# A two-layer graph network on one core: parts for the nodes stage and four further edits

**Profiler page.** One profiled execution on the slowest core, in us unless ns is written; L12 is line 12 of the kernel. 1 busy time (PEld: TensorE's weight loads), 2 busy tenths in 40 slices (PEclk: granted clock), 3 DMA queues, 4 the chain that ended last, 5 costly groups with the idle time before them and its releaser, 6 DMA issues. The chain is left out here.

```text
span 3622.0 us, 80596 instructions
## 1 busy us (share of the span) xinstructions
PE 2361.1 (65%) x28686; PEld 1969.6 (54%) x28686; DVE 2691.1 (74%) x7882; ACT 818.5 (23%) x2133; POOL 2326.7 (64%) x2318
## 2 busy tenths in 40 slices
PE   4246665555556666555566666568888888888885
PEld 3134444434344444434444545368878887888884
DVE  5347776666667777666777774788988988889996
ACT  1001111101011111110111111234444444444442
POOL 1777777777777777777777750046656665666664
PEclk9867666666667676666666775589999999999998
DMA  3356555555556555555655550034434444444432
GB/s 71 91 142 153 131 129 128 129 128 129 129 136 151 137 129 129 129 128 128 154 141 129 131 133 1 0 116 142 141 130 143 141 142 131 141 141 143 142 135 86
DMA packets 174896, 451.90 MB, mean 125 GB/s; under 512 B 78204, under 2 KB 86172, under 8 KB 156460
## 3 DMA queue, kind: packets, MB, share of 16 engines
q1 hardware_dynamic: 116552, 393.72, 37.5%
q0 software_dynamic: 51712, 53.25, 7.4%
q10 hardware_dynamic: 6372, 1.41, 0.2%
HBM read 383.50 MB, written 64.73 MB: 124 GB/s over the span
## 5 line engine op out<-in xcount | busy, mean ns | idle before, releaser
L406 POOL DMA_INDIRECT gathered<-a_table,block_ids x1612 | 1586.0, 984 | 560.0 <-issue 491.3
L1064 POOL TENSOR_TENSOR messages<-messages 128x476 f32<-128x476 f32 x343 | 336.7, 982 | 564.8 <-DVE messages L1109 564.8
L597 DVE TENSOR_TENSOR messages<-messages 128x256 f32<-128x256 f32 (+1 forms) x441 | 184.3, 418 | 499.6 <-ACT messages L446 487.1
L445 ACT ACTIVATE messages<-before_relu 128x256 f32<-128x256 f32 (+1 forms) x441 | 167.6, 380 | 1529.0 <-PE before_relu L505 1526.9
L505 PE MATMUL before_relu<-rows_of_a,identity_f 128*128 128x256 f32 (+1 forms) x882 | 322.9, 454 | 258.8 <-DMA rows_of_a<-a_rows_by_edge 258.8
L988 PE MATMUL kv_up<-qkv_parts,gathers 128*128 128x128 bf16 x7203 | 461.5, 220 | 0.0
L1067 POOL TENSOR_TENSOR messages<-messages 128x476 f32<-128x476 f32 x343 | 398.9, 1163 | 62.1 <-POOL messages L1064 62.1
L988 PEld LDWEIGHTS kv_up<-qkv_parts,gathers 128*128 128x128 bf16 x7203 | 410.7, 98 | 0.0
L1025 ACT COPY scatter<-scatter_turned 128x896 bf16<-128x896 bf16 x343 | 310.9, 907 | 365.0 <-PE scatter_turned L975 365.0
L1084 DVE TENSOR_SCALAR gathers<-id_rows_spread,iota_part_from 128x1792 bf16<-128x1792 bf16 x343 | 384.8, 1122 | 4.6 <-DMA id_rows_spread<-id_rows 4.6
L997 PE MATMUL sums<-messages,scatter 128*128 128x204 bf16 x2401 | 278.1, 254 | 166.3 <-POOL messages L1067 166.3
(11 more groups left out here) (176 smaller groups left out, 3610.2 us busy)
## 6 DMA issues: line engine op xcount, KB each, us to landing
id_rows_spread<-id_rows SPq DMA_DIRECT2D x343, 448.0 KB, 3.6
edges_turned<-edge SPq DMA_DIRECT2D x196, 560.0 KB
rows_of_a<-a_rows_by_edge SPq DMA_DIRECT2D x49, 1120.0 KB
a_rows_by_edge<-gathered SPq DMA_DIRECT2D x44, 1120.0 KB, 4.3
gathered<-a_table,block_ids POOLq DMA_INDIRECT x1612
qkv_table<-qkv_parts SPq DMA_DIRECT2D x50, 144.0 KB, 3.5
a_rows_by_edge<-gathered SPq DMA_DIRECT2D x4, 576.0 KB, 2.8
a_table<-a_rows SPq DMA_DIRECT2D x13, 128.0 KB, 2.0
```

The source lines that it names most:

```text
L406: pool.indirect_dma_start(GB[s][:, k * F:k * F + F], None, atable, bass.IndirectOffsetOnAxis(block_ids[s][:, k:k + 1], 0)).then_inc(s_gb[s ...
L1064: pool.tensor_tensor(m[:, :, 1, :], m[:, :, 0, :], top[:, :, 0, :], ALU.subtract).then_inc(s_r1, 1)
```

**Timings so far.**

| | before |
|---|---|
| time, median of 3 runs | 3619.94 us (3618.9 to 3623.67) |
| profiled execution, its own time | 3623.79 us |
| its span in the profile | 3622.0 us |
| VectorE (DVE) busy | 2691.1 us, 74% |
| TensorE (PE) busy | 2361.1 us, 65% |
| GpSimd (POOL) busy | 2326.7 us, 64% |
| ScalarE (ACT) busy | 818.5 us, 23% |

**Reference program.**

```python
def _L0_gnn_ref(node_feat, edge_feat, src, dst, W1, b1, W2, b2, gamma, beta):
    z = jnp.concatenate([node_feat[src], edge_feat], axis=-1)
    m = jax.nn.relu(z @ W1 + b1) @ W2 + b2
    msum = jax.ops.segment_sum(m, dst, num_segments=n_nodes)
    deg = jax.ops.segment_sum(jnp.ones((dst.shape[0],), m.dtype), dst, num_segments=n_nodes)
    x = msum / jnp.maximum(deg, 1.0)[:, None] + node_feat
    return gamma * (x - mean(x)) * jax.lax.rsqrt(var(x) + 1e-5) + beta

def _L1_gnn_ref(embeds, rows, cols, qTrans, kTrans, vTrans):
    q, k, v = embeds[rows] @ qTrans, embeds[cols] @ kTrans, embeds[cols] @ vTrans   # four heads of 16
    expAtt = jnp.exp(jnp.clip(jnp.einsum('ehd,ehd->eh', q, k), -10.0, 10.0))
    att = expAtt / (jax.ops.segment_sum(expAtt, rows, n_nodes)[rows] + 1e-08)
    return jax.ops.segment_sum((att[:, :, None] * v).reshape(-1, 64), rows, n_nodes)

h = jnp.maximum(_layernorm(x), 0.0)
x = x + _L0_gnn_ref(h, edge_attr_32, src, dst, ...)
h = jnp.maximum(_layernorm(x), 0.0)
x = x + _L1_gnn_ref(h, src, dst, ...)
```

**Patch.**

`prepare` and `nodes` work on four parts of 12, 12, 12 and 13 tiles; in `nodes` the normalisation of a part stands between the subtractions for q, k and v of the part before, and ScalarE makes the float32 copy of q, k and v. `prepare` counts the sampled ids first and loads the first two blocks of ids. In `layer0` one-hots, places and rank one-hots have two buffers each, and the placing matmuls of a window stand in one piece among the rank matmuls of the next. The loop of `layer1` is written out. `finish` divides and stores in four parts.

```diff
+PARTS = [(0, 12), (12, 24), (24, 36), (36, NT)]
-PAIR = 12 * PER
+PAIR = 2 * PER
...
 def prepare
+            for c, (a, e) in enumerate(PARTS):
+                whole = min(e, NT - 1)
+                sp.dma_start(t["x"][:, a:whole, :], x[a * P:whole * P, :].rearrange("(t p) f -> p t f", p=P)).then_inc(s_x[c], 16)
+                if c == 0:
+                    sp.dma_start(si[:, :], sampled).then_inc(s_s, 16)
...
+            for m in range(2):
+                sp.dma_start(t["block_ids"][m][:, :], src[P * WT * m:P * WT * (m + 1)].rearrange("(p k) -> p k", k=WT)).then_inc(t["ids_in"][m], 16)
...
-            v.wait_ge(s_x, 32)
-            layer_norm(v, link, t["x"], t["h"], sq, st, s_h, s_sqrt, 1)
...
+            for c, (a, e) in enumerate(PARTS):
+                v.wait_ge(s_x[c], 32 if e == NT else 16)
+                layer_norm(v, link, t["x"], t["h"], sq, st, s_h, s_sqrt, c + 1, a, e)
...
 def layer0
-        OH = sb("bin_onehots", [P, WT, NT], BF16)
+        OH = [sb(f"bin_onehots{n}", [P, WT, NT], BF16) for n in range(2)]
...
                 for c in range(NC):
                     a, m = at_chunk[c], RC[c]
+                    if c == 2 and not first:
+                        placing(n - 1, 1 - s)
...
                 for g in range(NGR):
                     sums(n, s, half, g)
                     if g:
-                        placing(n, g - 1)
                         add(n, g - 1)
-                placing(n, NGR - 1)
                 add(n, NGR - 1)
...
-            def onehots(n):
-                if not (isinstance(n, int) and n == 0):
-                    v.wait_ge(s_pl, n)
+            def onehots(n, s):
+                if not (isinstance(n, int) and n < 2):
+                    v.wait_ge(s_pl, n - 1)
...
 def nodes, TensorE
+            def qkv(c):
+                pe.wait_ge(s_h, 9 * (c + 1))
+                for g in pairs[c]:
+                    turn_h(g)
+                    if g > pairs[c][0]:
+                        project(g - 1)
+                project(pairs[c][-1])
...
 def nodes, ScalarE
+                    act.copy(t["qkv"][:, 2 * q:2 * q + n, 0, :], up)
+                    act.copy(qkvf[:, 2 * q:2 * q + n, :], up).then_inc(s_hi, 1)
...
 def nodes, VectorE
-                    v.tensor_copy(qkvf[:, 2 * g:2 * g + m, :], pq[g % 2][:, 0:m * 3 * F].rearrange("p (t f) -> p t f", t=m))
...
+            def norms(c, before):
+                a, e = PARTS[c]
+                flat = lambda s: s.rearrange("p (a f) -> p a f", a=1).to_broadcast([P, e - a, F])
+                centre(c, y, y, lambda k: before(k))
+                scale(c, 0, y)
+                before(2)
+                link(v.tensor_tensor(y[:, a:e, :], y[:, a:e, :], flat(t["gb"][:, 0, :]), ALU.mult))
+                link(v.tensor_tensor(y[:, a:e, :], y[:, a:e, :], flat(t["gb"][:, 1, :]), ALU.add))
+                before(3)
+                link(v.tensor_tensor(t["x"][:, a:e, :], t["x"][:, a:e, :], y[:, a:e, :], ALU.add))
+                centre(c, t["x"], t["h"], lambda k: before(4) if k else None)
+                scale(c, 1, t["h"])
+                v.tensor_scalar(t["h"][:, a:e, :], t["h"][:, a:e, :], 0.0, None, ALU.max).then_inc(s_h, 1)
+                before(5)
...
+            average(0)
+            norms(0, lambda k: None)
+            for c in range(1, len(PARTS)):
+                first = pairs[c - 1][0]
+
+                def pair_before(k):
+                    rest_of(first + k)
+                    if k:
+                        low_of(first + k - 1)
+
+                average(c)
+                norms(c, pair_before)
+                low_of(first + 5)
...
 def layer1, on TensorE, ScalarE, GpSimd and VectorE
-            with pe.Fori(0, TURNS) as o:
+            for o in range(TURNS):
...
 def finish
+            for c, (a, e) in enumerate(PARTS):
+                whole = min(e, NT - 1)
+                sp.wait_ge(s_done, c + 1)
+                sp.dma_start(out[a * P:whole * P, :].rearrange("(t p) f -> p t f", p=P), t["x"][:, a:whole, :]).then_inc(s_o, 16)
```

More of the change, by code:

```diff
@@ L41 @@
 MW = F + 2
-assert sum(RC) == WT and NT % 2 == 1 and sum(BLOCKS) == ET
+assert sum(RC) == WT and NT % 2 == 1 and [e for a, e in PARTS[:-1]] == [3 * QT, 6 * QT, 9 * QT] and BLOCKS[1] == WT and sum(BLOCKS) == ET
 def last_block(n):
@@ L117, in gnn @@
         t["sum"] = t["out"][:, :, 0:MW]
-        prepare(nc, t, x, sampled, w1, b1, w2, b2, gamma, beta, wq, wk, wv, atable)
+        t["block_ids"] = [sb(f"block_ids{n}", [P, WT], I32) for n in range(2)]
+        t["ids_in"] = [keep.enter_context(nc.semaphore(f"block_ids_in{n}")) for n in range(2)]
+        prepare(nc, t, x, src, sampled, w1, b1, w2, b2, gamma, beta, wq, wk, wv, atable)
         layer0(nc, t, src, dst, edge, atable, a_rows, id_rows)
@@ L142, in _, with prepare @@
             sp.wait_ge(s, 16)
-def prepare(nc, t, x, sampled, w1, b1, w2, b2, gamma, beta, wq, wk, wv, atable):
+def prepare(nc, t, x, src, sampled, w1, b1, w2, b2, gamma, beta, wq, wk, wv, atable):
     with ExitStack() as ctx:
@@ L255, in _ @@
             pe.wait_ge(s_c, 1)
-            pe.wait_ge(s_h, 5)
+            pe.wait_ge(s_b, 1)
+            pe.matmul(pc[:, :], t["ones"][:, 0:1], below[:, :], start=True, stop=True).then_inc(s_pc, 1)
             pe.wait_ge(s_w, 16 * 13)
             for g in range(NA + 1):
+                if g in (0, 3, 6, 9):
+                    pe.wait_ge(s_h, 5 * (g // 3 + 1))
                 if g < NA:
@@ L272, in _, with layer_norm @@
                     last.then_inc(s_pa, 1)
[L273 to L285, removed]
+def layer_norm(v, link, x, y, sq, st, s_h, s_sqrt, roots, a=0, e=NT):
+    full = [P, e - a, F]
+    b = lambda c: c.rearrange("p (t a) -> p t a", a=1).to_broadcast(full)
+    link(v.tensor_reduce(st[:, 0, a:e], x[:, a:e, :], AX.X, ALU.add))
+    link(v.tensor_scalar(st[:, 0, a:e], st[:, 0, a:e], 1.0 / F, None, ALU.mult))
+    link(v.tensor_tensor(y[:, a:e, :], x[:, a:e, :], b(st[:, 0, a:e]), ALU.subtract))
+    link(v.tensor_tensor(sq[:, a:e, :], y[:, a:e, :], y[:, a:e, :], ALU.mult))
+    v.tensor_reduce(st[:, 1, a:e], sq[:, a:e, :], AX.X, ALU.add).then_inc(s_h, 4)
     v.wait_ge(s_sqrt, roots)
-    link(v.reciprocal(st[:, 0, :], st[:, 2, :]))
-    link(v.tensor_tensor(y[:, 0:NT, :], y[:, 0:NT, :], b(st[:, 0, :]), ALU.mult))
+    link(v.reciprocal(st[:, 0, a:e], st[:, 2, a:e]))
+    link(v.tensor_tensor(y[:, a:e, :], y[:, a:e, :], b(st[:, 0, a:e]), ALU.mult))
 def tiles(g):
@@ L302, in layer0 @@
         eT = [sb(f"edges_turned{n}", [P, WIN]) for n in range(2)]
-        block_ids = [sb(f"block_ids{n}", [P, WT], I32) for n in range(2)]
+        block_ids, s_bi = t["block_ids"], t["ids_in"]
         GB = [sb(f"gathered{n}", [P, WT * F]) for n in range(2)]
@@ L314, in layer0 @@
         bins = sb("bin_of", [P, WT], BF16)
-        OH = sb("bin_onehots", [P, WT, NT], BF16)
-        OHv = sb("bin_places", [P, WT, 2, NT], BF16)
+        OH = [sb(f"bin_onehots{n}", [P, WT, NT], BF16) for n in range(2)]
+        OHv = [sb(f"bin_places{n}", [P, WT, 2, NT], BF16) for n in range(2)]
         low = sb("lowest", [P, WT])
@@ L320, in layer0 @@
         rank = sb("rank", [P, WT])
-        RK = sb("rank_onehots", [P, WT, P], BF16)
+        RK = [sb(f"rank_onehots{n}", [P, WT, P], BF16) for n in range(2)]
         cnt = sb("earlier_tiles", [WT, NT], BF16)
@@ L334, in layer0 @@
         s_et = [sem(f"edges_in{n}") for n in range(2)]
-        s_bi = [sem(f"block_ids_in{n}") for n in range(2)]
         s_gb = [sem(f"block_gathered{n}") for n in range(2)]
@@ L449, in window @@
                 counts(n)
+                if not (isinstance(n, int) and n == 0):
+                    placed(n - 1)
+                if isinstance(n, int) and n == NT - 1:
+                    placed(n)
                 for g in range(NGR):
                     relu(n, s, g)
-                placed(n)
             for n in range(3):
                 window(n, n % 2)
-            with act.Fori(0, (NT - 3) // 2) as o:
+            with act.Fori(0, (NT - 5) // 2) as o:
                 window(o * 2 + 3, 1)
                 window(o * 2 + 4, 0)
+            for n in range(NT - 2, NT):
+                window(n, n % 2)
             act.wait_ge(s_pl_out, 32 * NT)
@@ L468, in bring @@
                 for k in range(WT):
-                    last = pe.matmul(pcnt[:, :], later[:, WT - 1 - k:2 * WT - 1 - k], OH[:, k, :], start=(k == 0), stop=(k == WT - 1))
+                    last = pe.matmul(pcnt[:, :], later[:, WT - 1 - k:2 * WT - 1 - k], OH[s][:, k, :], start=(k == 0), stop=(k == WT - 1))
                 last.then_inc(s_cnt, 1)
@@ L482, in bring, with placing @@
                     last.then_inc(s_rk, 1)
-            def placing(n, g):
-                if g == 0:
-                    pe.wait_ge(s_rdy, n + 1)
-                    if not (isinstance(n, int) and n == 0):
[L488 to L493, removed]
+            def placing(n, s):
+                pe.wait_ge(s_rdy, n + 1)
```

(246 more changed lines are left out.)

75 lines of the change are left out of this document (22 added, 53 removed).

**Forecast.** The prediction took GpSimd's chain of row gathers to bound the first layer. Savings of 16 + 19 + 28 + 3 + 4 = 70 us gave 3,550 us, with 3,515 to 3,588 in 8 of 10 cases.

**Effect.** New time over old: 1.023, so slower.

The changed kernel takes 3716.34 us (median of three runs, 3675.49 to 3720.98) against 3619.94 us before (3618.9 to 3623.67): the ratio is 1.023, 95% interval 1.0119 to 1.0342. It is slower, by 1.2% to 3.4% as far as these runs tell, where 70 us less was forecast.

What follows compares the result with a forecast made beforehand.

Steps and rivals of the forecast that it cites:

- The gathers set the pace of the first layer: First layer: GpSimd's chain of 1,612 row gathers, not a compute engine, sets the pace and ends near 2,148 us.
- what shortens a window in its middle comes back as waiting for gathered rows: First layer's windows: time saved mid-window returns as waiting for gathered rows, since the diff leaves the gather chain unchanged.
- only the two ends of the gather chain can give time: First layer: only the gather chain's start, 16 us, and its end, 19 us, can give time.
- The gathers start 16 us earlier: Start of first layer: four-part normalising, early id counting and ids already loaded give 16 us; first turn near 20 us.
- The last windows follow the gathers more closely: End of first layer: placing matmuls out of the split groups let the last windows follow the gathers closely, 19 us.
- The nodes stage is 28 us shorter: Nodes stage: three serial steps overlapped become VectorE's sum plus some 24 us of waits, 123 us, 28 us less.
- The second layer written out gives 3 us: Second layer: unrolling its loop was taken as 3 us less.
- Storing in parts gives 4 us: Output stage: storing the output in parts was taken as 4 us less.
- The strongest way to slower: Second layer: straight-line code waits for instructions, 0.4 us in each of 343 units, 137 us, 3,687 us; chance of slower 0.05.

**Why the prediction was wrong.**

The main cause: `prepare` in four parts puts 26 more VectorE instructions ahead of the first layer's window loop, whose body of 292 instructions has not changed in length. From its new place the loop waits for instructions at two points of every turn, 296.6 us in 22 turns, where the kernel before waited 3.5 us at the first and at the second not at all. The last window ends at 2331.88 us; with 32 further small instructions (memsets of one element) ahead of the loop it ends at 2185.93 us, and the kernel takes 3570.38 us instead of 3716.34. With 26 memsets put ahead of the loop in the kernel before, that one takes 3822.3 us instead of 3623.22. So the same gaps can be taken out of the changed kernel and put into the old one, with nothing else touched. That it is instructions that come late shows in the DMA queue that carries them: in each of the 44 gaps one of its packets moves, and the waiting operation starts 1.2 to 2.4 us after it. The 296.6 us of gaps cost 146 us at the end, because part of them lies where the windows would have waited for gathered rows: TensorE's waits for these are 63.7 us here, and 355.0 us with the 32 instructions.

The Trainium skill (Runtime: NRT & Kernel Launch, Instruction fetch mechanics) says that most engines (TensorE holds more) hold two blocks of 256 instructions, filled in order, and that a taken branch to a target outside them waits for a transfer. By that, as an estimate: if the second gap, about 16 instructions into the body, is a block's end, the body has 16 in one block, 256 in the next and 20 in a third; 26 places earlier it fits two with a few to spare, 8 places later it still needs three, 32 later two. The kernel before, the changed one and the three with 32, 26 and 8 memsets all agree with it: two gaps a turn where the count gives three blocks, none where it gives two.

Point by point, each with the step of the forecast that it tests:

- The gathers set the pace of the first layer, what shortens a window in its middle comes back as waiting for gathered rows, and only the two ends of the gather chain can give time. This is the step that failed: it held the windows to be shorter, never longer, and so had no term for a window that is held up. In the changed kernel the two windows of a turn took 51.8 and 38.7 us on average, 45.2 us each, while before, with the gathers as the bound, a window came every 42.0 us; so the windows became the bound, and a gather once waited 46.93 us for ids. With the gaps taken out (32 instructions more) a window again comes every 42.0 us, and the gathers end at 2,130 us, 18 us earlier than before: there the step holds.
- The gathers start 16 us earlier: right, 17.2 (70.95 to 53.79 us). TensorE turned the first rows at 17.11 us instead of 33.03, where about 20 was forecast.
- The last windows follow the gathers more closely, 19 us: mis-sized even without the gaps. With them taken out, the last sums were kept 20.0 us earlier than before, of which the earlier start of the gathers accounts for 17.2; the rest is about 3. The last window began 12.8 us behind the last gather there, against 18.8 before, but took 4 us longer: the last two windows took 39.0 and 43.2 us, against 40.8 and 39.1. A window that waits for nothing took 38.6 us instead of about 40, so taking the placing matmuls out of the groups is worth 1.5 us a window and not 2.5, and the last window has to place its own edges ahead of its first group: its first split waited 6.12 us.
- The nodes stage is 28 us shorter: 12.0 (153.98 to 141.93 us). The forecast's own terms, 152.4 less 123, give 29. VectorE's busy time was sized well, 102.25 us against the 99 of the sum; the waits were 40 us and not 24. Two of the three overlapped parts begin with 5.8 us in which VectorE waits for the first q, k and v of the part before. TensorE's granted clock is 0.50 throughout, its 1.2 GHz level, as before.
- The second layer written out gives 3 us: 16.8 (1206.2 to 1189.4 us from its first gather matrix to its last message product), and 17.6 in the kernel with 32 instructions more. Before, TensorE waited 12.7 us at four points and VectorE 7.7 us at two with "issue" as the cause; written out, these waits are gone.
- Storing in parts gives 4 us: 3.0 (18.8 to 15.8 us).
- The strongest way to slower is that the straight-line second layer waits for instructions, 3,687 us at an assumed 0.4 us a unit. The cost was named and its place was wrong: the code that was written out ran without such waits, and the loop that stayed a loop paid them.

Sizes aside, the terms sum to a gain: with the loop back in a good place the kernel takes 3570.38 us, 53 us under the kernel before (3623.22), where 70 was forecast. That the sum comes this near owes something to luck, since 16 us too few from the nodes stage and 16 too few from the end of the gathers are partly made up by 14 too many from the second layer. What the forecast lacked is a term for where unchanged code comes to stand.

Open in part is what sets the length of a gap. In the changed kernel with 8 memsets the first gap of a turn took 2.7 to 4.5 us in the first nine turns and 9.0 to 9.9 us in the 13 behind them. One of the short and one of the long gaps, each with the queues that moved data in it (packets, MB, share of the 16 DMA engines); q1 carries the loads and stores that SyncE sends, q0 the gathers:

```profile
674.29 0.20 DVE L571 TENSOR_SCALAR tile_of<-ids 128x70 int32<-128x70 int32 x1 [2.66 <-issue]
...
q0 software_dynamic: 64, 0.07, 14.4%
q14 instruction: 1, 0.01, 0.9%
```

```profile
1121.44 0.41 DVE L571 TENSOR_SCALAR tile_of<-ids 128x70 int32<-128x70 int32 x1 [9.40 <-issue]
...
q1 hardware_dynamic: 156, 1.94, 98.0%
q0 software_dynamic: 84, 0.10, 5.5%
q14 instruction: 1, 0.01, 0.4%
```

All 13 long gaps and one short one (4.46 us) began while other transfers kept the DMA engines full; in the other eight short ones the engines were at most a quarter busy with them. That the instructions queue behind such transfers fits this, and it would fit the wide spread of the changed kernel's times (3675.49 to 3720.98 us), but no run changed the traffic alone, so it is not shown.

**What to carry to other kernels.**

A change ahead of a loop can slow the loop without touching it: look at the first operation of the body and a few operations behind it for idle time put down to "issue", and at the packets of the engine's instruction queue during the loop (10 before against 101 in the changed kernel). A body of 292 instructions ran free of charge from one place and cost 13.5 us a turn from another, so after any edit to the same engine's earlier code compare these rows before judging the edit itself. A few cheap instructions ahead of the loop tell a bad place from a bad edit, and here 32 of them turned a loss of 2.3% into a gain of 1.5%.

**What the runs showed of the hardware.**

- A loop's cost depends on its place in the engine's stream: the same 292 instructions waited 3.5 us in all at their first operation in 22 turns, or 297.0 us at two operations, with 26 memsets between the two cases.
- The wait is split: in the three kernels that show it, 6.9 to 9.4 us on average at the loop's first operation and 4.0 to 4.6 us at a second point. With the body 8 instructions later in the stream, the second point moved from the first one-hots to `out_of_bin`, about 8 instructions nearer to the body's start.
- In each of the 44 gaps of the changed kernel an 8 KB packet of VectorE's instruction queue moves, and the operation starts 1.2 to 2.4 us after its end. In the kernel with 8 memsets a gap of 2.66 us fell where SyncE's transfers moved nothing, one of 9.40 us where they kept the DMA engines 98.0% busy.
- The second layer's 19,194 matmuls, written out in a row, showed no wait of TensorE for instructions (12.7 us at four points while they stood in a loop); here straight-line code was free of waits that a loop paid.
